# Moving three small operations of a fused attention kernel between VectorE, ScalarE and GpSimd

## The chip, the cores and the metric

The kernel runs on one core of a Trainium2 chip. The metric is the time of one execution on the device, in microseconds (us), as a median over several. The engines are named as in the profile: PE (TensorE's matmuls), PEld (its weight loads), DVE (VectorE), ACT (ScalarE), POOL (GpSimd) and SP (the queue that issues most DMAs).

## What is computed

One layer over x of shape (8, 512, 256): a layernorm, then x plus attention of it plus a mixture of experts of it. The part that matters here is the attention, with 16 heads of 64:

```python
q, k, v = split(xn @ qkv_w.T)                    # 16 heads of 64, 512 positions, 8 batches
q, k = rope(q), rope(k)
scores = einsum('bhqd,bhkd->bhqk', q, k) * SCALE
attn = softmax(scores - p * log1p(a * dist))     # p, a: one number per head
out = einsum('bhqk,bhkd->bhqd', attn, v)
y = x + out.reshape(...) @ out_w.T + experts(xn)
```

## The kernel before

Three stages follow each other: prepare (layernorm, routing, tables, weights), experts, and attention, which takes the last 960 us or so. The change is in attention alone. There the work goes in **quads**. One quad is a block of 128 query rows of one batch for a group of four heads; four quads (the four row blocks) make a **group**, four groups a batch, 8 batches: 128 quads, numbered n, and 32 groups, numbered g. Two quads make a **unit** of the context (the attention's output before the last projection): unit = n // 2, two in each group.

Every f32 matrix is handed to PE as two f16 parts, high and low, so nearly each tile needs a cast (high, mostly on ACT) and a subtraction (low = value - high, on DVE or POOL). In one quad:

- PE computes the scores of four heads into four PSUM tiles (scores, L1336), transposes the probabilities of two heads of the quad before (transposes, L1351), computes probabilities times values of two quads back (values, L1361), and does two **fills** (fill, L1294): pieces of the projections of a later group or of the output.
- DVE takes each head's scores, scales them, adds the bias strip and keeps the row's extreme value in neg_max (negate, L1203, four a quad: u = 0 to 3). In between it reads the fills, and behind the fourth negate it splits the transposed probabilities (pair_low, L1217). In every odd quad it divides the context by the sums of the rows into ctxt (read_context, L1223).
- ACT takes the exponentials (exponentials, L1095). Heads 0 and 1 (the pair that PE transposes) are taken as they are; heads 2 and 3 (the pair that a DMA transposes) are scaled by P_SCALE through the bias, for which `shift` (L1107) adds a constant to two elements of neg_max in each row, once all four negates are done. `scale_sums` (L1113) brings the sums of heads 0 and 1 to the same scale, once a unit. ACT also makes the high parts: turned_high, prob_high, and context_hi (L1118) from ctxt.
- POOL makes the low part of heads 2 and 3 (prob_low, L995, once a quad), rotates and splits queries and keys (multiply, rotate, low), and, in the groups j = 1 to 3 of a batch, gathers and combines the experts' rows (gather L1002, combine L1013).
- SP issues the DMA transposes: turn_probs (L933) once a quad, turn_context (L940) once a group, each behind a wait for the low part.

Each engine runs its instructions in the order in which they are written out (quad in each engine's block; on POOL group, L1022). Semaphores tie them together. Of those that the change touches: `negated` (each negate), `shifted`, `exp_done`, `sums_scaled`, `ctx_read` (ctxt is written), `ctx_hi`, `ctx_lo`. ctxt is a single tile. In the kernel before, DVE both writes it and, as context_lo (L1232), reads it last, so its own order keeps the two apart. DVE does context_lo behind the first negate of every even quad, for the unit that it read in the quad before.

PE's transposes(n) wait for pair_low(n - 1); PE's scores of the next quad wait for the negates of this one; the third and fourth exponentials wait for shift; prob_high, prob_low and the DMA transpose follow on these.

Of the kernel before, what the change touches and what calls it, by code (L numbers as in the profile page):

```python
# [18 lines left out]
ALU = mybir.AluOpType  # L19
# [5 lines left out]
NB, S, M = 8, 512, 256  # L25
# [799 lines left out]
def attention(nc, sem, x, out, xt_dram, xcur, x_loaded, expert_dram, source_dram, gate_dram, ident, wt, wot, trig,  # L825
# [8 lines left out]
    with ExitStack() as ctx:  # L834
# [46 lines left out]
        ctx_hi, ctx_lo, ctx_turned = sem("ctx_hi"), sem("ctx_lo"), sem("ctx_turned")  # L881
        filled, x_free = sem("filled"), sem("x_free")
        val_hi = sem("val_hi")
        shifted, sums_scaled = sem("max_shifted"), sem("sums_scaled")
        multiplied, rotated = sem("multiplied"), sem("rotated")
        parts_hi, parts_lo = sem("parts_hi"), sem("parts_lo")

# [20 lines left out]
        def wait(eng, s, v):  # L908

            if v > 0:  # L910
                eng.wait_ge(s, v)
# [63 lines left out]
        def _(pool):  # L975
# [7 lines left out]
            def rotate(F, w, fills):  # L983

                pool.wait_ge(x_free, fills)
                if w:
                    pool.wait_ge(multiplied, F)
                pool.wait_ge(parts_lo, 2 * F + w)
                nc.gpsimd.tensor_tensor(rot[:], prods[:, 0:2, :], prods[:, 2:4, :], ALU.add).then_inc(rotated, 1)  # L989
# [5 lines left out]
            def prob_low(n):  # L995
                if n < 0:
# [2 lines left out]
                nc.gpsimd.tensor_tensor(prob_parts[:, n % 2, 1], prob[:, (2 * n + 1) % 3], prob_parts[:, n % 2, 0],  # L999
                                        ALU.subtract).then_inc(prob_lo, 1)  # L1000

            def gather(b, half):  # L1002

                if half == 0:
                    pool.wait_ge(routes_loaded, 32 * b + 32)
                wait(pool, combined, 2 * b + half)
                for i in range(2):
                    nc.gpsimd.indirect_dma_start(
                        got[:, i, :], None, expert_dram[:, :],
                        bass.IndirectOffsetOnAxis(ap=source[:, 2 * half + i:2 * half + i + 1], axis=0),  # L1010
                        bounds_check=E * C - 1, oob_is_err=False).then_inc(gathered, 16)
# [10 lines left out]
            def group(b, j):  # L1022
                g = NG * b + j
                F = ahead(b, j)
                prob_low(4 * g)
                if b == 0 and j == 0:
                    combine(0, 1)
                if b < NB - 1 and j:
                    if j > 1:
                        combine(b + 1, j - 2)  # L1030
                    if j < 3:
                        gather(b + 1, j - 1)
                if F:
                    rotate(F, 0, fills_before(b, 8 * j) + 2)
                prob_low(4 * g + 1)
                if F:
                    multiply(F, fills_before(b, 8 * j) + 5)
                if F:
                    low(F, 0)
                prob_low(4 * g + 2)  # L1040
                if F:
                    rotate(F, 1, fills_before(b, 8 * j) + 6)
                prob_low(4 * g + 3)
                if F:
                    low(F, 1)

            gather(0, 0)
            rotate(1, 0, FIRST_FILLS.index((1, "qk", 1)) + 1)
# [6 lines left out]
            for b in range(NB):  # L1055
                for j in range(NG):
                    group(b, j)

        @block.scalar
        def _(act):  # L1060
# [43 lines left out]
                                     bias=neg_max[:, 2 * (s % 3) + q:2 * (s % 3) + q + 1], scale=-1.0,  # L1104
                                     accum_out=total).then_inc(exp_done, 1)

            def shift(n):  # L1107

                act.wait_ge(negated, 4 * n + 4)
                i = 2 * ((2 * n + 1) % 3)  # L1110
                nc.scalar.activation(neg_max[:, i:i + 2], neg_max[:, i:i + 2], ACT.Copy, bias=LOG_P_SCALE).then_inc(shifted, 1)

            def scale_sums(unit):  # L1113

                act.wait_ge(exp_done, 8 * unit + 6)
                nc.scalar.activation(sums[:, unit % 2, :, 0:2], sums_pe[:, unit % 2], ACT.Copy, scale=P_SCALE).then_inc(sums_scaled, 1)

            def context_hi(unit):  # L1118

                two = slice(2 * (unit % 2), 2 * (unit % 2) + 2)  # L1120
# [8 lines left out]
            def quad(n, b, q):  # L1129
                read_fill(b, 2 * q)  # L1130
                if n:
                    turned_high(n - 1)
                exponentials(n, 0)
                exponentials(n, 1)
                shift(n)
                if n % 2:
                    scale_sums(n // 2)
                exponentials(n, 2)
                read_fill(b, 2 * q + 1)
                exponentials(n, 3)  # L1140
                if n % 2 and n >= 3:
                    context_hi(n // 2 - 1)
                prob_high(n)
                if n % 2 and ahead(b, q // TPB):
                    high(ahead(b, q // TPB), n % 4 // 2)
                if q == 4 and b:
                    act.wait_ge(x_free, fills_before(b, 8))
                    act.dma_start(out[b - 1].rearrange("(t p) m -> p t m", p=P), yacc[:]).then_inc(y_stored, 16)
                if q == 8 and b < NB - 1:
                    act.wait_ge(x_free, fills_before(b, 16))  # L1150
                    load_residual(b + 1)
# [15 lines left out]
        def _(dve):  # L1167
# [49 lines left out]
            def pair_low(n):  # L1217
# [2 lines left out]
                                               scalar=P_SCALE, in1=pt_pe[:, n % 2, 0].rearrange("p q k c -> p q (k c)"),  # L1220
                                               op0=ALU.mult, op1=ALU.subtract).then_inc(turned_lo, 1)

            def read_context(unit):  # L1223

                dve.wait_ge(pv_done, 4 * unit + 4)
                dve.wait_ge(sums_scaled, unit + 1)
                nc.vector.reciprocal(rsum[:], sums[:, unit % 2].rearrange("p n u -> p (n u)")).then_inc(chain, 1)
                dve.wait_ge(chain, unit + 1)
                nc.vector.tensor_tensor(ctxt[:].rearrange("p (i d) -> p i d", d=D), ps_o[:].rearrange("p (i d) -> p i d", d=D),
                                        rsum[:].unsqueeze(2).to_broadcast([P, 8, D]), ALU.mult).then_inc(ctx_read, 1)  # L1230

            def context_lo(unit):  # L1232

                two = slice(2 * (unit % 2), 2 * (unit % 2) + 2)
                dve.wait_ge(ctx_hi, unit + 1)
                nc.vector.tensor_tensor(ctx_parts[:, 1, two].rearrange("p t c -> p (t c)"), ctxt[:],
                                        ctx_parts[:, 0, two].rearrange("p t c -> p (t c)"), ALU.subtract).then_inc(ctx_lo, 1)

            def quad(n, b, q):
                j, t = divmod(q, TPB)  # L1240
                if q:
                    read_fill(b, 2 * q - 1)
                elif b:
                    read_fill(b - 1, PAIRS - 1)
                negate(n, j, t, 0)
                if n % 2 == 0 and n >= 4:
                    context_lo(n // 2 - 2)
                negate(n, j, t, 1)
                negate(n, j, t, 2)
                read_fill(b, 2 * q)  # L1250
                negate(n, j, t, 3)
                if n % 2 and n >= 3:
                    read_context(n // 2 - 1)
                if n:
                    pair_low(n - 1)
# [25 lines left out]
            over_quads(quad)  # L1281
            read_fill(NB - 1, PAIRS - 1)
            pair_low(NB * QUADS - 1)
            context_lo(NB * QUADS // 2 - 2)
            read_context(NB * QUADS // 2 - 1)
            context_lo(NB * QUADS // 2 - 1)
            for i in range(2):
                read_y(NB - 1, 0, i, fills_before(NB - 1, PAIRS) + i)

# [142 lines left out]
```

## Time and profile before

| | us |
|---|---|
| median of 3 runs | 1314.49 (1299.93 to 1322.87) |
| the profiled execution | 1322.87 |
| its span, first to last instruction | 1321.1 |
| granted clock of PE, mean | 0.94 |
| instructions | 35412 |

The page gives each engine's busy time as a share of the span, the groups of instructions by line (count, mean duration, idle time before them and what ended it), and for the DMAs the time from issue to landing. ACT is busy 76% of the span and POOL 57%. The attention stage begins at about 360 us; ahead of it lie the stages that the change leaves alone. A duration in the trace counts from where the engine takes the instruction up, so an instruction that is held by something other than a semaphore shows as a longer one, not as idle time before it.

### The profile page before, as it was taken

How to read it: one execution, taken by the hardware profiler on the slowest of the kernel's cores; microseconds unless marked ns; L12 is line 12 of the kernel's file. 1: busy time of each engine (PE TensorE's matmuls, PEld its weight loads, DVE VectorE, ACT ScalarE, POOL GpSimd, SP SyncE). 2: the span in 40 equal slices, each digit the busy share in tenths (PEclk: the TensorE clock that was granted, in tenths of full speed). 3: DMA queues.
4: the chain of work that ended last, by engine and by line, in shares of the span. 5: the costliest groups of instructions: out<-in, count | busy, mean ns of one | idle time of the engine just before them, and what ended most of it. 6: DMA issues, size and time to landing. Idle time of an engine off the chain costs nothing.

```text
span 1321.1 us, 35412 instructions
## 1 busy us (share of the span) xinstructions
PE 1126.0 (85%) x14436; PEld 806.2 (61%) x14436; DVE 1099.0 (83%) x2125; ACT 1004.5 (76%) x1987; POOL 755.5 (57%) x417
## 2 busy tenths in 40 slices
PE   5630999997599898799989989897999998899984
PEld 5630888895266566466656666664666666566653
DVE  7864899994489798889878888889999898889883
ACT  2775788881288798589878988876898898789972
POOL 3045000001388777567776787776777878777631
PEclk9975999998899899899999999998999999999987
DMA  8625667661047466356665675564457566655654
GB/s 267 243 60 203 233 232 232 231 211 40 0 75 147 78 113 135 70 100 94 126 113 90 117 141 85 93 125 91 91 97 153 104 108 122 111 87 104 117 97 80
DMA packets 390289, 165.79 MB, mean 125 GB/s; under 512 B 340722, under 2 KB 380671, under 8 KB 390128
## 3 DMA queue, kind: packets, MB, share of 16 engines
q1 hardware_dynamic: 377856, 143.26, 50.7%
q0 software_dynamic: 4352, 12.41, 2.9%
q10 hardware_dynamic: 7920, 7.87, 1.9%
q8 instruction: 114, 1.87, 0.6%
q14 instruction: 47, 0.39, 0.1%
HBM read 58.79 MB, written 21.00 MB: 60 GB/s over the span
## 4 chain that ended last, share of the span: by engine, by line
PE 29%; DVE 18%; issue 11%; DMA 7%; ACT 6%; POOL 5%; another core or an unknown queue 0%; DVEq 0%; SPq 0%; POOLq 0%; ACTq 0%
DVE prob L1213 8%; PE ps_x L1302 7%; PE ps_s L1346 7%; PE ps_x L1312 5%; PE ps_t L1357 4%; PE ps_o L1377 4%; DVE prods L1179 3%; DMA ot<-ctx_parts 3%; DMA pt_dma<-prob_parts 2%; PE ps_x L1321 2%; ACT prob L1103 2%; POOL prob_parts L999 2%; DVE yacc L1190 2%; DMA res<-in_L_attn_x_dram 2%; ACT pt_pe L1087 1%
## 5 line engine op out<-in xcount | busy, mean ns | idle before, releaser
L999 POOL TENSOR_TENSOR prob_parts<-prob,prob_parts 128x1024 f16<-128x1024 f32 x128 | 276.1, 2157 | 230.7 <-ACT prob_parts L1093 230.4
L1103 ACT ACTIVATE prob<-prob,neg_max 128x512 f32<-128x512 f32 x512 | 364.3, 714 | 24.1 <-DVE neg_max L1213 22.0
L1213 DVE CUSTOM_DVE_ANT_0 prob<-ps_s,strips,score_scale 128x512 f32<-128x512 f32 x512 | 364.6, 745 | 17.9 <-PE ps_s L1346 13.7
L1346 PE MATMUL ps_s<-parts 32*128 32x512 f16 x3072 | 209.9, 396 | 13.3 <-DVE neg_max L1213 12.9
L1302 PE MATMUL ps_x<-xcur,wqkv_hi 128*128 128x512 f16 x512 | 163.6, 403 | 62.5 <-DVE prods L1179 33.1
L1219 DVE SCALAR_TENSOR_TENSOR pt_pe<-ps_t,pt_pe 128x1024 f16<-128x1024 f32 x128 | 155.8, 1218 | 30.5 <-ACT pt_pe L1087 30.5
L989 POOL TENSOR_TENSOR rot<-prods 128x1024 f32<-128x1024 f32 x62 | 146.7, 2366 | 17.3 <-DVE parts L1264 16.9
L1346 PEld LDWEIGHTS ps_s<-parts 32*128 32x128 f16 x3072 | 72.8, 96 | 128.3 <-issue 56.0
L1357 PEld LDWEIGHTS ps_t<-ident,prob 128*128 128x128 f32 x1024 | 112.3, 143 | 61.3 <-issue 40.3
L1357 PE MATMUL ps_t<-ident,prob 128*128 128x128 f32 x1024 | 142.7, 283 | 4.5 <-DVE pt_pe L1219 4.5
L993 POOL TENSOR_TENSOR parts<-rot,parts 128x1024 f16<-128x1024 f32 x62 | 137.3, 2214 | 6.3 <-ACT parts L1082 6.3
L1087 ACT ACTIVATE pt_pe<-ps_t 128x1024 f16<-128x1024 f32 x128 | 130.7, 1021 | 11.5 <-PE ps_t L1357 11.5
L1093 ACT CAST prob_parts<-prob 128x1024 f16<-128x1024 f32 x128 | 133.6, 1044 | 2.0
L1179 DVE TENSOR_TENSOR prods<-ps_x,trig 128x1024 f32<-128x1024 f32 x93 | 113.1, 1216 | 11.3 <-PE ps_x L1302 11.3
L1377 PE MATMUL ps_o<-val_hi,pt_dma 128*128 128x64 f16 x2048 | 112.4, 194 | 10.8 <-DMA pt_dma<-prob_parts 10.3
L626 POOL DMA_DIRECT2D expert_dram<-xa x16 | 11.5, 721 | 176.1 <-ACT xa L667 176.1
L1302 PEld LDWEIGHTS ps_x<-xcur,wqkv_hi 128*128 128x128 f16 x512 | 43.7, 100 | 111.2 <-DVE prods L1179 38.4
L1377 PE MATMUL ps_o<-val_hi,pt_pe 128*128 128x64 f16 x2048 | 110.5, 193 | 1.0 <-DVE pt_pe L1219 1.0
L1321 PE MATMUL ps_x<-wout_hi,ot 128*128 128x256 f16 x512 | 98.7, 281 | 12.1 <-DMA ot<-ctx_parts 11.1
L1377 PEld LDWEIGHTS ps_o<-val_hi,pt_pe 128*128 128x128 f16 x2048 | 103.4, 98 | 8.7 <-DVE pt_pe L1219 1.1
L1377 PEld LDWEIGHTS ps_o<-val_hi,pt_dma 128*128 128x128 f16 x2048 | 99.5, 98 | 11.6 <-DMA pt_dma<-prob_parts 9.6
L1377 PE MATMUL ps_o<-val_lo,pt_dma 128*128 128x64 f16 x1024 | 104.5, 194 | 0.1
(190 smaller groups left out, 2682.2 us busy)
## 6 DMA issues: line engine op xcount, KB each, us to landing
raw<-in_L_ffn_w_dram SPq DMA_DIRECT2D x32, 1024.0 KB, 6.9
xa<-in_L_attn_x_dram SPq DMA_DIRECT2D x8, 512.0 KB, 6.5
xt_dram<-xth SPq DMA_DIRECT2D x8, 512.0 KB, 5.1
slots_dram<-zeros SPq DMA_DIRECT2D x4, 1024.0 KB, 8.2
xa<-slots_dram SPq DMA_DIRECT2D x16, 256.0 KB, 5.3
expert_dram<-xa POOLq DMA_DIRECT2D x16, 256.0 KB, 6.5
xcur<-xt_dram SPq DMA_DIRECT2D x8, 512.0 KB, 4.6
res<-in_L_attn_x_dram ACTq DMA_DIRECT2D x8, 512.0 KB, 3.9
```

The source lines that it names most:

```text
L989: nc.gpsimd.tensor_tensor(rot[:], prods[:, 0:2, :], prods[:, 2:4, :], ALU.add).then_inc(rotated, 1)
L993: nc.gpsimd.tensor_tensor(parts[:, (2 * F + w) % 5, 1], rot[:], parts[:, (2 * F + w) % 5, 0], ALU.subtract).then_inc(parts_lo, 1)
L999: nc.gpsimd.tensor_tensor(prob_parts[:, n % 2, 1], prob[:, (2 * n + 1) % 3], prob_parts[:, n % 2, 0], ALU.subtract).then_inc(prob_lo, 1)
L1087: nc.scalar.activation(pt_pe[:, n % 2, 0].rearrange("p q k c -> p q (k c)"), ps_t[:], ACT.Copy, scale=P_SCALE).then_inc(turned_hi, 1)
L1103: nc.scalar.activation(prob[:, s % 3, q, :], prob[:, s % 3, q, :], ACT.Exp, bias=neg_max[:, 2 * (s % 3) + q:2 * (s % 3) + q + 1], scale=-1 ...
L1179: nc.vector.tensor_tensor(to[:, 2 * half:2 * half + 2, :], ps_x[:].unsqueeze(1).to_broadcast([P, 2, S]), table, ALU.mult).then_inc(x_free, 1)
L1213: nc.vector.tensor_tensor_reduce(prob[:, s % 3, q, :], ps_s[u][:], strips[:, HG * j + u, start:start + S], score_scale[:, 0:1], 3.0e38, AL ...
L1219: nc.vector.scalar_tensor_tensor(out=pt_pe[:, n % 2, 1].rearrange("p q k c -> p q (k c)"), in0=ps_t[:], scalar=P_SCALE, in1=pt_pe[:, n % 2 ...
L1302: last = nc.tensor.matmul(ps_x[:], wt[a][:, kt, c:c + P], xcur[:, x, kt, :], start=(m == 0), stop=(m == 3 * KT - 1))
L1346: last = nc.tensor.matmul(ps_s[h][:], parts[rows, 2 * F % 5, a, f, t * P:(t + 1) * P], parts[rows, (2 * F + 1) % 5, c, f, :], start=(i == ...
L1357: last = nc.tensor.transpose(ps_t[:, q, kt * P:(kt + 1) * P], prob[:, 2 * n % 3, q, kt * P:(kt + 1) * P], ident[:])
L1377: last = nc.tensor.matmul(ps_o[:, c:c + D], pt[:, n % 2, x, q, kt, :], val[a][:, g, kt, u * D:(u + 1) * D], start=(m == 0), stop=(m == 3 * ...
```

## The change

Three small operations change their engine, and a wait is added.

- `context_lo` goes from DVE to POOL, for unit 2g-1 behind rotate(F, 0) and ahead of prob_low(4g + 1), for unit 2g at the end of the group behind low(F, 1), and for the last unit at the very end.
- `shift` goes from ACT to DVE, as a tensor_scalar, behind the fourth negate of each quad and ahead of read_context and pair_low.
- `scale_sums` goes from ACT to DVE, as a tensor_scalar at the head of read_context; the semaphore sums_scaled becomes one more step of DVE's own chain.
- DVE now waits for ctx_lo of the unit before, in read_context, before it writes ctxt again.

```diff
+            def context_lo(unit):
+                if unit < 0:
+                    return
+                two = slice(2 * (unit % 2), 2 * (unit % 2) + 2)
+                pool.wait_ge(ctx_hi, unit + 1)
+                nc.gpsimd.tensor_tensor(ctx_parts[:, 1, two].rearrange("p t c -> p (t c)"), ctxt[:],
+                                        ctx_parts[:, 0, two].rearrange("p t c -> p (t c)"), ALU.subtract).then_inc(ctx_lo, 1)
...
                 if F:
                     rotate(F, 0, fills_before(b, 8 * j) + 2)
+                context_lo(2 * g - 1)
                 prob_low(4 * g + 1)
...
                 if F:
                     low(F, 1)
+                context_lo(2 * g)
...
-            def shift(n):
-
-                act.wait_ge(negated, 4 * n + 4)
-                i = 2 * ((2 * n + 1) % 3)
-                nc.scalar.activation(neg_max[:, i:i + 2], neg_max[:, i:i + 2], ACT.Copy, bias=LOG_P_SCALE).then_inc(shifted, 1)
-
-            def scale_sums(unit):
-
-                act.wait_ge(exp_done, 8 * unit + 6)
-                nc.scalar.activation(sums[:, unit % 2, :, 0:2], sums_pe[:, unit % 2], ACT.Copy, scale=P_SCALE).then_inc(sums_scaled, 1)
...
                 exponentials(n, 1)
-                shift(n)
-                if n % 2:
-                    scale_sums(n // 2)
                 exponentials(n, 2)
...
+            def shift(n):
+
+                dve.wait_ge(negated, 4 * n + 4)
+                i = 2 * ((2 * n + 1) % 3)
+                nc.vector.tensor_scalar(neg_max[:, i:i + 2], neg_max[:, i:i + 2], LOG_P_SCALE, None, ALU.add).then_inc(shifted, 1)
+
             def read_context(unit):
 
                 dve.wait_ge(pv_done, 4 * unit + 4)
-                dve.wait_ge(sums_scaled, unit + 1)
+                nc.vector.tensor_scalar(sums[:, unit % 2, :, 0:2], sums_pe[:, unit % 2], P_SCALE, None, ALU.mult).then_inc(chain, 1)
+                dve.wait_ge(chain, 2 * unit + 1)
                 nc.vector.reciprocal(rsum[:], sums[:, unit % 2].rearrange("p n u -> p (n u)")).then_inc(chain, 1)
-                dve.wait_ge(chain, unit + 1)
+                dve.wait_ge(chain, 2 * unit + 2)
+                wait(dve, ctx_lo, unit)
                 nc.vector.tensor_tensor(ctxt[:].rearrange("p (i d) -> p i d", d=D), ps_o[:].rearrange("p (i d) -> p i d", d=D),
                                         rsum[:].unsqueeze(2).to_broadcast([P, 8, D]), ALU.mult).then_inc(ctx_read, 1)
...
                 negate(n, j, t, 0)
-                if n % 2 == 0 and n >= 4:
-                    context_lo(n // 2 - 2)
                 negate(n, j, t, 1)
                 negate(n, j, t, 2)
                 read_fill(b, 2 * q)
                 negate(n, j, t, 3)
+                shift(n)
                 if n % 2 and n >= 3:
                     read_context(n // 2 - 1)
```

## Rows read from the trace of the kernel before

**Rows 1.** The page, busy us and share of the span.
```profile
PE 1126.0 (85%) x14436; PEld 806.2 (61%) x14436; DVE 1099.0 (83%) x2125; ACT 1004.5 (76%) x1987; POOL 755.5 (57%) x417
```

**Rows 2.** Busy us in two stretches: PE, PEld, DVE, ACT, POOL; PE's clock; DMA.
```profile
1043.40:1096.40 53.00, 52.59 (x787) 36.43 (x786) 49.19 (x99) 48.83 (x107) 41.75 (x20) 1.00 0.60 101
411.50:1242.00 830.50, 765.03 (x10977) 515.97 (x10977) 732.64 (x1373) 688.16 (x1485) 618.36 (x307) 0.97 0.59 107
```

**Rows 3.** Groups by line from 430 us: count, busy us, mean ns, idle before.
```profile
L1236 DVE TENSOR_TENSOR ctx_parts<-ctxt,ctx_parts 128x512 f16<-128x512 f32 x59 | 86.8, 1472 | 0.4 <-ACT ctx_parts L1124 0.4
...
L1111 ACT ACTIVATE neg_max<-neg_max 128x2 f32<-128x2 f32 x118 | 23.3, 198 | 33.0 <-DVE neg_max L1213 33.0
...
L1018 POOL TENSOR_TENSOR got<-got,gate_now 128x512 f32<-128x512 f32 x13 | 13.5, 1040 | 5.2 <-DMA res<-in_L_attn_x_dram 5.2
```

**Rows 4.** Timeline, DVE's context_lo and POOL: start us, duration us, engine, line.
```profile
412.13 0.69 DVE L1236 TENSOR_TENSOR ctx_parts<-ctxt,ctx_parts 128x512 f16<-128x512 f32 x1
...
443.27 2.13 POOL L999 TENSOR_TENSOR prob_parts<-prob,prob_parts 128x1024 f16<-128x1024 f32 x1 [1.95 <-ACT prob_parts L1093]
...
443.31 2.64 DVE L1236 TENSOR_TENSOR ctx_parts<-ctxt,ctx_parts 128x512 f16<-128x512 f32 x1
...
910.60 2.38 POOL L989 TENSOR_TENSOR rot<-prods 128x1024 f32<-128x1024 f32 x1
...
911.14 8.85 DVE L1236 TENSOR_TENSOR ctx_parts<-ctxt,ctx_parts 128x512 f16<-128x512 f32 x1
...
917.30 2.12 POOL L993 TENSOR_TENSOR parts<-rot,parts 128x1024 f16<-128x1024 f32 x1
...
1242.66 0.69 DVE L1236 TENSOR_TENSOR ctx_parts<-ctxt,ctx_parts 128x512 f16<-128x512 f32 x1
```

**Rows 5.** Timeline of an undisturbed group, DVE and POOL.
```profile
1043.46 0.69 DVE L1236 TENSOR_TENSOR ctx_parts<-ctxt,ctx_parts 128x512 f16<-128x512 f32 x1
...
1046.11 2.14 POOL L993 TENSOR_TENSOR parts<-rot,parts 128x1024 f16<-128x1024 f32 x1
...
1047.21 0.08 DVE L1213 DVE_READ_ACCUMULATOR2_ANT neg_max<- 128x1 f32 x1
...
1050.23 2.13 POOL L999 TENSOR_TENSOR prob_parts<-prob,prob_parts 128x1024 f16<-128x1024 f32 x1 [1.99 <-ACT prob_parts L1093]
...
1053.82 0.08 DVE L1213 DVE_READ_ACCUMULATOR2_ANT neg_max<- 128x1 f32 x1
...
1054.68 2.36 POOL L989 TENSOR_TENSOR rot<-prods 128x1024 f32<-128x1024 f32 x1
1058.50 2.14 POOL L999 TENSOR_TENSOR prob_parts<-prob,prob_parts 128x1024 f16<-128x1024 f32 x1 [1.46 <-ACT prob_parts L1093]
...
1060.17 0.09 DVE L1213 DVE_READ_ACCUMULATOR2_ANT neg_max<- 128x1 f32 x1
...
1066.48 0.08 DVE L1213 DVE_READ_ACCUMULATOR2_ANT neg_max<- 128x1 f32 x1
...
1067.12 2.37 POOL L989 TENSOR_TENSOR rot<-prods 128x1024 f32<-128x1024 f32 x1
...
1096.41 0.69 DVE L1236 TENSOR_TENSOR ctx_parts<-ctxt,ctx_parts 128x512 f16<-128x512 f32 x1
```

**Rows 6.** Single lines in earlier stages: durations ns min/median/max, first and last start.
```profile
L66 DVE TENSOR_SCALAR expo_e<-expo_e x16: 169/170/426, 122.7 to 294.4; 128x2 int32<-128x2 int32 x16
...
L352 DVE TENSOR_SCALAR xa<-xa,moments,sd x24: 399/444/639, 12.2 to 43.4; 128x256 f32<-128x256 f32 x24
...
L262 POOL TENSOR_SCALAR xa<-xa,moments,sd x8: 1284/1344/1407, 12.2 to 42.7; 128x256 f32<-128x256 f32 x8
...
L362 DVE TENSOR_SCALAR turns<-ang x1: 427/427/427, 45.9 to 45.9; 128x512 f32<-128x512 f32 x1
...
L405 DVE TENSOR_SCALAR coef<-coef x1: 175/175/175, 62.0 to 62.0; 128x16 f32<-128x16 f32 x1
...
L118 POOL DMA_INDIRECT slots_dram<-xa,scatter_to x32: 970/973/1734, 79.2 to 127.3; - x32
```

More of the change, by code:

```diff
@@ L883, in attention @@
         val_hi = sem("val_hi")
-        shifted, sums_scaled = sem("max_shifted"), sem("sums_scaled")
+        shifted = sem("max_shifted")
         multiplied, rotated = sem("multiplied"), sem("rotated")
@@ L1057, in _ @@
                     group(b, j)
+            context_lo(2 * NB * NG - 1)
         @block.scalar
@@ L1221, in pair_low @@
                                                op0=ALU.mult, op1=ALU.subtract).then_inc(turned_lo, 1)
+            def shift(n):
+                dve.wait_ge(negated, 4 * n + 4)
+                i = 2 * ((2 * n + 1) % 3)
+                nc.vector.tensor_scalar(neg_max[:, i:i + 2], neg_max[:, i:i + 2], LOG_P_SCALE, None, ALU.add).then_inc(shifted, 1)
             def read_context(unit):
                 dve.wait_ge(pv_done, 4 * unit + 4)
-                dve.wait_ge(sums_scaled, unit + 1)
+                nc.vector.tensor_scalar(sums[:, unit % 2, :, 0:2], sums_pe[:, unit % 2], P_SCALE, None, ALU.mult).then_inc(chain, 1)
+                dve.wait_ge(chain, 2 * unit + 1)
                 nc.vector.reciprocal(rsum[:], sums[:, unit % 2].rearrange("p n u -> p (n u)")).then_inc(chain, 1)
-                dve.wait_ge(chain, unit + 1)
+                dve.wait_ge(chain, 2 * unit + 2)
+                wait(dve, ctx_lo, unit)
                 nc.vector.tensor_tensor(ctxt[:].rearrange("p (i d) -> p i d", d=D), ps_o[:].rearrange("p (i d) -> p i d", d=D),
                                         rsum[:].unsqueeze(2).to_broadcast([P, 8, D]), ALU.mult).then_inc(ctx_read, 1)
[L1232 to L1237, printed above, removed]
             def quad(n, b, q):
@@ L1283, in _ @@
             pair_low(NB * QUADS - 1)
-            context_lo(NB * QUADS // 2 - 2)
             read_context(NB * QUADS // 2 - 1)
-            context_lo(NB * QUADS // 2 - 1)
             for i in range(2):
```

## The prediction

> **What bounds the kernel now.** I read the page's shares first, then the busy time of each engine in two stretches, then the groups by line, then the timeline of one group of four quads. The page has PE at 85% and DVE at 83% of the span [rows 1], so the shares do not name the bound. The stretches do. In an undisturbed one, two groups long, PE is busy 52.59 of 53.00 us at full granted clock, DVE 49.19 and POOL 41.75 [rows 2]. There PE is the bound and a group takes 26.5 us: context_lo of the same place starts at 1043.46 and at 1096.41, two groups later [rows 5]. Over 28 groups, from the context_lo at 412.13 to the one at 1242.66, a group takes 830.5/28 = 29.66 us [rows 4], and PE is busy only 765 of those 830.5 us [rows 2]. So about 3.2 us of each group is disturbance, 95 us in all. That is what a change in the small work of DVE and POOL can win back, and it can also add to it.
>
> One disturbance is the instruction that the change takes from DVE. context_lo (L1236) takes 0.69 us where nothing holds it, and 1472 ns on average over 59 of them [rows 3, 4]. The timeline shows why: at 443.31 it starts just after POOL's prob_low (443.27, 2.13 us) and takes 2.64 us, so that it ends 0.55 us after POOL's instruction; at 911.14 it starts under a run of four POOL tensor_tensors without a gap, the first at 910.60, the last from 917.30 to 919.42, and ends at 919.99 [rows 4]. So a DVE operation that needs what POOL holds waits to the end of POOL's tensor_tensor, and now and then to the end of a run of them.
>
> **The change part by part.**
>
> *DVE loses context_lo.* Its own cost is some 0.65 us, twice a group: 1.3 us. Its stalls are 1472 - 690 = 782 ns on average, 1.6 us a group, 46 us in the 59 [rows 3]. The other half of the 3.2 us is not its doing.
>
> *POOL gains it.* The nearest row is POOL's own tensor_tensor of the same size, 1040 ns (L1018) [rows 3]; I take 1.15, twice a group. The one for unit 2g stands behind low(F, 1), which ends at 1048.25; POOL then idles 1.99 us before prob_low at 1050.23 [rows 5], so it is hidden. The one for unit 2g-1 waits for ctx_hi, which ACT gives just before prob_high; POOL idles 1.46 us ahead of the prob_low at 1058.50 [rows 5], so prob_low comes 0.1 to 0.2 us late, and with it the DMA transpose of the probabilities behind it in SP's queue. Where POOL also combines and gathers and comes late, it costs its full 1.15; there is one such group in each of 7 batches: at most 8 us in all. turn_context in SP's queue, which waits for ctx_lo, keeps its place to 0.5 us. DVE's new wait for ctx_lo, before it overwrites ctxt, is met early: unit 2g-1 is due on POOL at about 1058.7, and the next read_context starts after the negate of 1066.48 [rows 5]. Queued behind that wait are pair_low and the next negates, on which PE's transposes and scores wait; the cover is over 7 us, so I count nothing.
>
> *ACT loses shift and scale_sums.* 128 operations of 198 ns [rows 3] and 64 of about the same: 1.2 us a group. ACT is not the bound; I count no gain.
>
> *DVE gains shift and the scaling of the sums*, 128 and 64 tensor_scalar over two and four f32 elements, SBUF to SBUF. Where nothing holds one of 128x2 it takes 0.17 us [rows 6], with the gap behind it 0.20: 6 x 0.20 = 1.2 us a group. The plain work of DVE stays as it was: 49.19/2 = 24.6 us a group, less 1.3, plus 1.2, is 24.5.
>
> The question is whether these small operations also wait for POOL. A tensor_scalar takes 175 ns over 16 elements and 427 ns over 512 [rows 6], 0.51 ns an element; DVE's tensor_tensor of 512 takes 690, so it runs at about half that rate. The single-source form thus moves two elements at a time, and needs a second way in and out, as a second input does. That two elements are enough for it is seen at L66, 128x2: 169 ns alone and up to 426 in a stretch in which POOL issues its indirect DMAs (L118, 970 ns each, the last at 127.3) [rows 6]. The bound from below: beside POOL's tensor_scalar of 128x256 (1.28 to 1.41 us) the six of L352 passed, none over 639 ns where one alone takes 399, a wait of 0.24 us [rows 6]. The bound from above: context_lo beside POOL's tensor_tensor of 1024 elements [rows 4]. POOL's work in this stage is nearly all of that kind, so the upper row is the nearer one, and I take it: they wait to the end of POOL's current instruction.
>
> The Trainium skill (SBUF — State Buffer, Who interferes with whom) says that a VectorE operation in a 2-port mode, tensor_scalar among them, and a GpSimd operation shut each other out for a whole instruction. The row of context_lo agrees; that of L352 does not, since six passed under two POOL instructions. By the rule the sum below stands, by L352 the change is a gain.
>
> **The sum for a group.** shift follows the fourth negate and stands ahead of pair_low. In an undisturbed group the fourth negates end at about 1047.29, 1053.90, 1060.26 and 1066.56, and POOL's current instruction at 1048.25, 1054.7, 1060.64 and 1067.15 [rows 5]: waits of 0.96, 0.8, 0.38 and 0.6, together 2.75 us. The scaling of the sums comes just behind the second and the fourth shift, when POOL has gone on to its next instruction: rotate at 1067.12, 2.37 us, all of it; behind the second shift rotate at 1054.68, 2.36 us, if POOL combined before, else nothing, so half. Together 3.5 us. DVE's group is then 24.5 + 2.75 + 3.5 = 30.8 us, above PE's 26.3: DVE becomes the bound. Of the 1.6 us of other disturbances I keep 1: 31.8. With a longer group POOL is busy a smaller share of it, (20.9 + 2.3)/31.8 = 73% against 79% in [rows 2], which takes 0.5 off the 6.25 us of waits: 31.3 against 29.66, +1.65 us, over 30 groups +50 us. What lies ahead of the first group and the tail behind the last stay.
>
> The profiled execution took 1322.87 us (span 1321.1), 8.4 above the median of 1314.49. 1322.9 + 50 = 1373, less 8.4: I predict **1364 us**.
>
> **The rivals.**
>
> *The small operations slip through*, held 0.24 us at most, as in L352. Then context_lo's stalls go, 46 us, less 8 on POOL in the late groups: 1314 - 38 = 1276 us. For it speaks that L352 is the only row in which the same operation of DVE meets a computing POOL; against it that POOL's instruction there was a tensor_scalar over 256 elements. It decides if the mean shift takes under 0.3 us. Chance 0.2.
>
> *They wait, but DVE had the time.* If the scaling of the sums finds POOL idle (no second wait), DVE's group is 24.5 + 2.75 = 27.3 us, above PE's 26.3 but under today's 29.66; with the 1.6 us of other disturbances 28.9, and with some loss at pair_low up to 30.4: -23 to +22 us, 1292 to 1337. Chance 0.15.
>
> *They lose the hand-over.* At 911.14 POOL went on three times while DVE waited [rows 4]. Each such loss is another 2.1 us or more. One lost in each group is 63 us, 1427; two are 1490. Chance 0.1 for more than 1430.
>
> *The forecast*, one instruction waited for at nearly each place, has the remaining 0.55, with its own range of 1341 to 1430.
>
> **How the numbers follow.** About 2% is what a measurement can tell here (the three times shown differ by 1.8%), so the edges are 1288 and 1341. Slower: 0.55 + 0.1 = 0.65. Same: 0.15. Faster: 0.2. The range takes in the forecast and the second rival and reaches into the first: 1280 leaves out about 0.12 below, 1435 about 0.08 above.
>
> **What would show it.** The mean duration of shift on DVE: 0.7 us or more by the forecast, under 0.3 by the first rival. The scaling of the sums in the fourth quad: over 2 us. DVE's busy share becomes the highest of the engines and PE's waits for pair_low (L1219) grow; a group takes 31 to 32 us. POOL's context_lo takes about 1.15 us. The prediction is wrong if shift's duration stays near 0.2 us, or if it is long and a group still takes under 30 us, because DVE idled there anyway.

## The result

The changed kernel takes 1367.87 us in the median of 4 runs (1359.71 to 1370.12), the kernel before 1312.35 (1299.93 to 1322.87): a ratio of 1.0445, with a 95% interval of 1.0353 to 1.0539. It is slower, and 3.9 us from the number on record. How much of that is the mechanism that was forecast, and how much is errors that made up for each other, is told below.

| us | before | after |
|---|---|---|
| median | 1312.35 | 1367.87 |
| profiled execution | 1322.87 | 1375.83 |
| its span | 1321.1 | 1374.1 |
| a group of four quads, mean of 28 | 29.66 | 31.49 |
| DVE, share of the span | 83% | 88% |

The page of the changed kernel: the shares, and three groups by line (count, busy us, mean ns, idle time before and what ended it). They answer to [rows 1] and [rows 3].

```profile
PE 1116.9 (81%) x14436; PEld 816.4 (59%) x14436; DVE 1208.9 (88%) x2253; ACT 980.7 (71%) x1795; POOL 822.6 (60%) x481
...
L1114 ACT ACTIVATE prob<-prob,neg_max 128x512 f32<-128x512 f32 x512 | 364.3, 716 | 152.0 <-DVE neg_max L1224 151.3
...
L1352 PE MATMUL ps_t<-ident,prob 128*128 128x128 f32 x1024 | 152.1, 296 | 112.4 <-DVE pt_pe L1216 111.6
...
L1224 DVE TENSOR_SCALAR neg_max<-neg_max 128x2 f32<-128x2 f32 x128 | 196.1, 1532 | 4.4
```

L1224 is shift on DVE: an operation on two elements that takes 1532 ns on average. Of its 196.1 us, 128 x 0.17 = 22 are its own; 174 are waits. Two things stand behind it: ACT's third exponential (151 us of idle time ended by it) and, behind pair_low (L1216), PE's transposes, 112 us against 4.5 before.

The new instructions by line: duration in ns, minimum/median/maximum, and first and last start.

```profile
L1224 DVE TENSOR_SCALAR neg_max<-neg_max x128: 168/676/8971, 363.8 to 1343.9; 128x2 f32<-128x2 f32 x128
...
L1229 DVE TENSOR_SCALAR sums<-sums_pe x64: 155/156/407, 383.0 to 1356.1; 128x4 f32<-128x4 f32 x64
...
L1007 POOL TENSOR_TENSOR ctx_parts<-ctxt,ctx_parts x64: 1152/1163/1180, 390.4 to 1358.0; 128x512 f16<-128x512 f32 x64
```

shift is held nearly everywhere (112 of the 128 take over 0.25 us); the scaling of the sums never was for more than 0.25 us; context_lo on POOL takes its plain 1.16 us.

The stretches, with the columns of [rows 2]: one group without a combine, and 28 groups.

```profile
861.90:891.20 29.30, 26.61 (x395) 18.23 (x394) 27.53 (x55) 23.88 (x48) 21.89 (x11) 1.00 0.54 92
417.80:1299.50 881.70, 761.48 (x10977) 527.33 (x10976) 835.49 (x1485) 668.31 (x1317) 671.49 (x362) 0.96 0.55 101
```

DVE is busy 835 of 881.7 us (95%) where it was 733 of 830.5 (88%), while PE's work is the same 761 us in a longer stretch. DVE is now the busiest engine, and much of its busy time is waiting. Even a group without a combine and without a long wait is now 29.3 us for 26.5.

DVE's timeline in that group, the rows that answer to the four fourth negates of [rows 5], and behind them POOL's timeline of the same stretch.

```profile
865.85 0.67 DVE L1224 TENSOR_SCALAR neg_max<-neg_max 128x2 f32<-128x2 f32 x1
...
872.46 1.24 DVE L1224 TENSOR_SCALAR neg_max<-neg_max 128x2 f32<-128x2 f32 x1
873.62 0.16 DVE L1229 TENSOR_SCALAR sums<-sums_pe 128x4 f32<-128x4 f32 x1
...
879.18 0.43 DVE L1224 TENSOR_SCALAR neg_max<-neg_max 128x2 f32<-128x2 f32 x1
...
886.76 1.68 DVE L1224 TENSOR_SCALAR neg_max<-neg_max 128x2 f32<-128x2 f32 x1
888.36 0.16 DVE L1229 TENSOR_SCALAR sums<-sums_pe 128x4 f32<-128x4 f32 x1
```
```profile
864.37 2.13 POOL L993 TENSOR_TENSOR parts<-rot,parts 128x1024 f16<-128x1024 f32 x1
866.46 1.15 POOL L1007 TENSOR_TENSOR ctx_parts<-ctxt,ctx_parts 128x512 f16<-128x512 f32 x1
...
871.33 2.35 POOL L989 TENSOR_TENSOR rot<-prods 128x1024 f32<-128x1024 f32 x1
...
877.45 2.14 POOL L999 TENSOR_TENSOR prob_parts<-prob,prob_parts 128x1024 f16<-128x1024 f32 x1
...
886.06 2.36 POOL L989 TENSOR_TENSOR rot<-prods 128x1024 f32<-128x1024 f32 x1
```

Start and duration added, each shift ends 0.02 us behind POOL's current instruction: 866.52 and 866.50; 873.70 and 873.68; 879.61 and 879.59; 888.44 and 888.42. The scaling of the sums follows in the same gap and is done in 0.16 us.

Where POOL runs on without a gap, shift waits for the run. The same two views in a late group, in which POOL has combined and gathered:

```profile
813.56 8.95 DVE L1224 TENSOR_SCALAR neg_max<-neg_max 128x2 f32<-128x2 f32 x1
```
```profile
812.55 2.36 POOL L989 TENSOR_TENSOR rot<-prods 128x1024 f32<-128x1024 f32 x1
814.86 1.16 POOL L1007 TENSOR_TENSOR ctx_parts<-ctxt,ctx_parts 128x512 f16<-128x512 f32 x1
815.98 2.12 POOL L999 TENSOR_TENSOR prob_parts<-prob,prob_parts 128x1024 f16<-128x1024 f32 x1
818.07 2.34 POOL L980 TENSOR_TENSOR prods<-proj,trig 128x1024 f32<-128x1024 f32 x1
820.37 2.11 POOL L993 TENSOR_TENSOR parts<-rot,parts 128x1024 f16<-128x1024 f32 x1
825.22 2.14 POOL L999 TENSOR_TENSOR prob_parts<-prob,prob_parts 128x1024 f16<-128x1024 f32 x1 [2.74 <-ACT prob_parts L1104]
```

The shift ends at 822.51, with the fifth of these POOL instructions (L993, 822.48; the first was running when it came), behind which POOL had to wait for ACT. Fourteen of the 128 shifts take over 3 us, all of them third quads, in the second and third group of each batch but the last: 103 us in all.

How the waits reach PE is seen in the chain of work of another group of 29.3 us. Each step is what the next one waited for; DVE's steps are negate (prob), shift (neg_max) and pair_low (pt_pe), and PE's transposes (ps_t) follow.

```profile
745.52 0.66 DVE prob L1210
...
746.22 1.25 DVE neg_max L1224
...
748.51 1.14 DVE pt_pe L1216
...
749.70 1.09 PE ps_t L1352 x8
...
759.31 0.66 DVE prob L1210
...
760.01 2.20 DVE neg_max L1224
...
763.35 1.23 DVE pt_pe L1216
...
764.62 0.66 PE ps_t L1352 x4
```

Between the two passes the chain runs through PE's work. The shifts of the second and the fourth quad are on it, where the scaling, the reciprocal and read_context also stand between shift and pair_low; those of the first and third are not. Without their own 0.17 us the two waits are 3.1 us, and the group is 2.8 us longer than one of the kernel before.

### The profile page after: what moved, and what is told of

The parts are those of the page before. It is cut to its first block, busy times and chain, and to the rows that moved or that the text cites. A ratio compares the mean times of both kernels' runs of the same rounds, so it can differ in the third digit from the quotient of the medians.

```text
span 1374.1 us, 35411 instructions
## 1 busy us (share of the span) xinstructions
PE 1116.9 (81%) x14436; PEld 816.4 (59%) x14436; DVE 1208.9 (88%) x2253; ACT 980.7 (71%) x1795; POOL 822.6 (60%) x481
## 4 chain that ended last, share of the span: by engine, by line
PE 31%; DVE 22%; issue 10%; POOL 6%; DMA 5%; ACT 2%; POOLq 0%; DVEq 0%; SPq 0%; ACTq 0%
PE ps_x L1297 8%; PE ps_t L1352 7%; DVE neg_max L1224 5%; DVE pt_pe L1216 5%; PE ps_x L1316 5%; DVE prob L1210 5%; PE ps_o L1372 4%; PE ps_s L1341 4%; DMA ot<-ctx_parts 3%; PE ps_x L1307 2%; DMA res<-in_L_attn_x_dram 2%; DVE yacc L1187 2%; POOL prob_parts L999 2%; POOL rot L989 2%; DVE val_lo L1167 1%
## 5 line engine op out<-in xcount | busy, mean ns | idle before, releaser
L1210 DVE CUSTOM_DVE_ANT_0 prob<-ps_s,strips,score_scale 128x512 f32<-128x512 f32 x512 | 359.3, 743 | 3.4 <-PE ps_s L1341 3.3
L1352 PE MATMUL ps_t<-ident,prob 128*128 128x128 f32 x1024 | 152.1, 296 | 112.4 <-DVE pt_pe L1216 111.6
L1352 PEld LDWEIGHTS ps_t<-ident,prob 128*128 128x128 f32 x1024 | 119.8, 150 | 171.3 <-DVE pt_pe L1216 160.3
L1224 DVE TENSOR_SCALAR neg_max<-neg_max 128x2 f32<-128x2 f32 x128 | 196.1, 1532 | 4.4
L1341 PE MATMUL ps_s<-parts 32*128 32x512 f16 x3072 | 190.1, 376 | 0.7 <-DVE neg_max L1210 0.6
L1297 PE MATMUL ps_x<-xcur,wqkv_hi 128*128 128x512 f16 x512 | 156.3, 388 | 34.1 <-ACT proj L1076 17.8
L1216 DVE SCALAR_TENSOR_TENSOR pt_pe<-ps_t,pt_pe 128x1024 f16<-128x1024 f32 x128 | 155.4, 1214 | 6.2 <-ACT pt_pe L1098 6.2
L993 POOL TENSOR_TENSOR parts<-rot,parts 128x1024 f16<-128x1024 f32 x62 | 132.3, 2134 | 6.3 <-ACT parts L1093 6.3
L1341 PEld LDWEIGHTS ps_s<-parts 32*128 32x128 f16 x3072 | 68.4, 93 | 98.2 <-issue 38.3
L1316 PE MATMUL ps_x<-wout_hi,ot 128*128 128x256 f16 x512 | 109.9, 301 | 11.5 <-DMA ot<-ctx_parts 10.6
L1372 PE MATMUL ps_o<-val_lo,pt_pe 128*128 128x64 f16 x1024 | 104.6, 194 | 0.0
```

The costliest lines, as they stand in the source:

```text
L1210: nc.vector.tensor_tensor_reduce(prob[:, s % 3, q, :], ps_s[u][:], strips[:, HG * j + u, start:start + S], score_scale[:, 0:1], 3.0e38, AL ...
L1216: nc.vector.scalar_tensor_tensor(out=pt_pe[:, n % 2, 1].rearrange("p q k c -> p q (k c)"), in0=ps_t[:], scalar=P_SCALE, in1=pt_pe[:, n % 2 ...
L1224: nc.vector.tensor_scalar(neg_max[:, i:i + 2], neg_max[:, i:i + 2], LOG_P_SCALE, None, ALU.add).then_inc(shifted, 1)
L1297: last = nc.tensor.matmul(ps_x[:], wt[a][:, kt, c:c + P], xcur[:, x, kt, :], start=(m == 0), stop=(m == 3 * KT - 1))
L1316: last = nc.tensor.matmul(ps_x[:, i * M:(i + 1) * M], ot[:, x, 2 * k + i, kt, :], wot[a][:, 2 * g + kt, :], start=(m == 0), stop=(m == 5))
L1341: last = nc.tensor.matmul(ps_s[h][:], parts[rows, 2 * F % 5, a, f, t * P:(t + 1) * P], parts[rows, (2 * F + 1) % 5, c, f, :], start=(i == ...
```

## The experiments

Each is compared with the kernel before on the same chip; the ratio has its 95% interval. Three questions: is it shift's wait that costs, or POOL's new work or the plain work on DVE; which forms wait; and how long.

### One part back, or one part alone

e1: shift goes back to ACT, the rest stays as changed.

```diff
@@ DVE
-                shift(n)
@@ ACT
                 exponentials(n, 1)
+                shift(n)
                 exponentials(n, 2)
```

> The changed kernel with shift alone back on ACT; context_lo stays on POOL and the scaling of the sums on DVE. Theory (shift's waits for POOL, 174 us of DVE time over 128 of them, are the loss): the whole loss goes, and the stalls of context_lo are gone too, so the time falls below the kernel before: 1270 to 1290 us, groups near 26.5 us where POOL does not combine. Rival A (POOL's extra 64 operations of 1.16 us and their place in its order are the loss): the time stays above 1340. Rival B (any small tensor_scalar on DVE waits for POOL, the scaling of the sums too): its 64 then show 1 us and more on average, 60 us of stalls, and the time is 1300 to 1320. By the theory alone the mean of the 64 is open: in the changed kernel they came right behind shift, when POOL had just been waited for; here they meet POOL at any point.

1321.32 us, ratio 1.0062 (1.0018 to 1.0106): the loss is gone, the gain did not come. The theory missed by 31 us, and rival B came out (1 us over its range): the 64 scalings of the sums, which had taken 156 ns in the changed kernel, are now held.

```profile
L1230 DVE TENSOR_SCALAR sums<-sums_pe x64: 165/901/3128, 384.6 to 1303.4; 128x4 f32<-128x4 f32 x64
```

From 430 us on their mean is 1115 ns. One of them beside POOL's rotate, in DVE's and in POOL's timeline:

```profile
889.92 2.35 DVE L1230 TENSOR_SCALAR sums<-sums_pe 128x4 f32<-128x4 f32 x1
```
```profile
889.89 2.36 POOL L989 TENSOR_TENSOR rot<-prods 128x1024 f32<-128x1024 f32 x1
```

So in the changed kernel this operation was of the waiting kind as well, but shift, one instruction ahead of it, had already brought DVE to a seam in POOL's work.

e4: in the kernel before, context_lo alone goes to POOL.

```diff
@@ POOL, group(b, j)
                     rotate(F, 0, fills_before(b, 8 * j) + 2)
+                context_lo(2 * g - 1)
                 prob_low(4 * g + 1)
...
                     low(F, 1)
+                context_lo(2 * g)
@@ DVE
-                if n % 2 == 0 and n >= 4:
-                    context_lo(n // 2 - 2)
...
+                wait(dve, ctx_lo, unit)
                 nc.vector.tensor_tensor(ctxt[:]...
```

> The kernel before with context_lo alone moved to POOL; shift and the scaling of the sums stay on ACT. Theory: DVE loses 1.3 us of work and 1.6 us of stalls a group and gains nothing; 1268 to 1290 us, within 1% of e1_shift_on_act, from which it differs only by 64 small operations on DVE. Rival A: 1340 or more. Rival C (the disturbances of the kernel before come from POOL's late combine and gather, and context_lo's stalls only show them): 1305 to 1320, as before.

1267.74 us, ratio 0.9671 (0.9601 to 0.9740): this part of the change is a gain of 45 us, and POOL's extra work is not the loss. The bound on e1 did not hold (54 us lie between the two, not 1%), for the reason just shown. In an undisturbed group PE is busy for all of the 26.40 us, and the chain of work stays on PE throughout; DVE is busy for 23.48 of them (27.53 of 29.30 after the change):

```profile
914.20:940.60 26.40, 26.37 (x396) 18.25 (x394) 23.48 (x48) 24.50 (x55) 22.10 (x12) 1.00 0.54 103
```

e3: in the kernel before, shift alone goes to DVE.

```diff
@@ DVE
                 negate(n, j, t, 3)
+                shift(n)
@@ ACT
-                shift(n)
```

> The kernel before with shift alone moved to DVE; context_lo stays on DVE, the scaling of the sums on ACT. Theory: shift waits as in the changed kernel (mean 1.2 to 1.7 us), and context_lo still has its own waits: 1365 to 1400 us, at or above the changed kernel. Rival A (POOL's extra work is the loss): 1310 to 1330.

1421.39 us, ratio 1.0864 (1.0775 to 1.0953): beyond the range that the theory gave, 108 us for shift alone. Two rows by line:

```profile
L1220 DVE TENSOR_SCALAR neg_max<-neg_max x128: 168/171/7707, 359.6 to 1390.8; 128x2 f32<-128x2 f32 x128
...
L1235 DVE TENSOR_TENSOR ctx_parts<-ctxt,ctx_parts x64: 681/2484/9010, 381.7 to 1403.7; 128x512 f16<-128x512 f32 x64
```

Half of the shifts pass at 171 ns, and their mean is 0.75 us where the theory had 1.2 to 1.7. But the median of context_lo went from 689 to 2484 ns: each wait on DVE moves the next one to another point of POOL's work, and here context_lo is held in 37 of 64 cases. The waits of both add up to 172 us, as much as shift's 174 in the changed kernel, and yet e3 is 54 us slower. How much of that is context_lo's plain 44 us, which are still on DVE, and how much the place of the waits was not taken apart.

e6: the changed kernel with the scaling of the sums alone back on ACT.

```diff
@@ DVE, read_context
-                nc.vector.tensor_scalar(sums[:, unit % 2, :, 0:2], sums_pe[:, unit % 2], P_SCALE, None, ALU.mult).then_inc(chain, 1)
+                dve.wait_ge(sums_scaled, unit + 1)
@@ ACT
                 exponentials(n, 1)
+                if n % 2:
+                    scale_sums(n // 2)
```

(The counts on `chain` go back to one step a unit.)

> The changed kernel with the scaling of the sums alone back on ACT; shift stays on DVE. Theory: behind shift the scaling finds POOL just waited for (median 156 ns in the changed kernel), so that taking it away gives back only its plain 0.2 us twice a group: 1355 to 1368 us, against 1321 to 1268 for the same step where shift is not on DVE. Rival (each of the two costs its own 50 us or so, and they add): 1310 to 1320.

1337.48 us, ratio 1.0191 (1.0101 to 1.0281). Between the two: 30 us come back, where the theory allowed 13, which is the plain work of 64 x 0.2 us. The rest is again where the waits fall:

```profile
L1231 DVE TENSOR_SCALAR neg_max<-neg_max x128: 168/875/9157, 365.6 to 1310.8; 128x2 f32<-128x2 f32 x128
```

The typical shift is longer than in the changed kernel (875 ns for 676), yet only 8 of them are over 3 us (70 us in all) instead of 14 (103). The gain lies in two places, by the groups measured from one second quad to the next: the second group of a batch, 31.9 us in the changed kernel, now takes 28.4 on average and loses the hand-over in one batch of seven; the fourth, 29.3, takes 27.8. The third stays at 35.8 and the first at 29.26.

### The form that waits

e2: shift as two operations on one element.

```diff
-                nc.vector.tensor_scalar(neg_max[:, i:i + 2], neg_max[:, i:i + 2], LOG_P_SCALE, None, ALU.add).then_inc(shifted, 1)
+                for k in range(i, i + 2):
+                    last = nc.vector.tensor_scalar(neg_max[:, k:k + 1], neg_max[:, k:k + 1], LOG_P_SCALE, None, ALU.add)
+                    last.then_inc(shifted, 1)
```

(ACT's wait on `shifted` counts the two steps.)

> The changed kernel with shift as two tensor_scalars of 128x1 in place of one of 128x2; nothing else differs. Theory (two elements are split over two ways into SBUF and so need what POOL holds; one element cannot be split): each takes about 154 ns (the 128x1 of the prepare stage took 154) and never waits; DVE gains 0.2 us a quad over the plain shift, and the time falls to 1270 to 1295 us, near that of e1_shift_on_act. Rival (a DVE instruction that both reads and writes SBUF waits for POOL whatever its size): the first of the two waits as shift did, 1.5 us on average, and the time stays at 1365 to 1390.

1339.47 us, ratio 1.0209 (1.0133 to 1.0286). The mechanism came out (142 to 155 ns each), the time did not (1270 to 1295 by the theory):

```profile
L1225 DVE TENSOR_SCALAR neg_max<-neg_max x256: 142/150/155, 366.8 to 1313.4; 128x1 f32<-128x1 f32 x128
...
L1231 DVE TENSOR_SCALAR sums<-sums_pe x64: 158/1346/3161, 385.5 to 1325.3; 128x4 f32<-128x4 f32 x64
```

Not one of the 256 is held, in a stage in which POOL is busy 78% of the time. With shift no longer waiting, the scaling of the sums waits in its place, as in e1.

e5: both cut to one element, the sums as four.

```diff
+                for k in range(4):
+                    last = nc.vector.tensor_scalar(sums[:, unit % 2, k // 2, k % 2:k % 2 + 1], sums_pe[:, unit % 2, k // 2, k % 2:k % 2 + 1],
+                                                   P_SCALE, None, ALU.mult)
+                    last.then_inc(chain, 1)
```

(shift is as in e2, and the counts on `chain` follow the new steps.)

> The changed kernel with every tensor_scalar that it adds to DVE cut to one element: shift as two, the scaling of the sums as four. The results so far (one-element shift 142 to 155 ns and never held; the scaling of the sums held for 60 us where shift does not precede it) say that only the form of two and more elements waits. Theory: none of the 512 instructions is over 0.2 us; DVE carries 8 x 0.18 + 8 x 0.18 = 2.9 us a group of plain work in place of 1.2, so it is at 26 us a group, level with PE: 1280 to 1300 us, above the 1268 of e4 and below the 1339 of e2. Rival (the scaling of the sums costs e1 its 53 us over e4 by its place on DVE ahead of the context, not by its wait): 1320 or more.

1271.48 us, ratio 0.9683 (0.9595 to 0.9770), a little under the range given. All parts of the change are in it, on the engines where the change put them, and DVE runs 512 small operations in place of 192; it is 96 us faster than the changed kernel and 46 faster than the one before.

```profile
L1225 DVE TENSOR_SCALAR neg_max<-neg_max x256: 142/150/156, 364.5 to 1242.1; 128x1 f32<-128x1 f32 x128
...
L1232 DVE TENSOR_SCALAR sums<-sums_pe x256: 140/144/155, 383.2 to 1254.5; 128x1 f32<-128x1 f32 x128
```

Of these 512, 416 lie wholly within a running tensor_tensor of POOL. That settles the cause of the loss: not the engine, not the count, not POOL's work, but the wait of the tensor_scalars with two and four elements. It is a matter of the form and not of the number of elements alone, as a row of the kernel before shows: DVE's reciprocal over eight elements, SBUF to SBUF, is never held, though 48 of the 64 lie within a tensor_tensor of POOL.

```profile
L1227 DVE RECIPROCAL rsum<-sums x64: 195/203/204, 382.3 to 1303.9; 128x8 f32<-128x8 f32 x64
```

The rows also agree with the Trainium skill (SBUF — State Buffer, Who interferes with whom), by which only VectorE operations in a 2-port mode or with two SBUF inputs contend with GpSimd. In which mode an operation ran, the trace does not tell.

e10: shift in its one-element form on DVE, the scaling of the sums on ACT.

> context_lo on POOL, shift on DVE in its one-element form, the scaling of the sums on ACT. It differs from e5_all_one_element by 0.75 us of plain DVE work in each unit and from e4_context_lo_alone_on_pool by ACT's 128 shifts (25 us). Theory (nothing on DVE is held by POOL; DVE and ACT both have room, PE at 26.2 to 26.6 us a group is the bound): 1262 to 1272 us, no more than 0.5% from either. Rival (ACT's plain work is on the path that sets the pace, so that taking shift off it pays): under 1255.

1269.42 us, ratio 0.9704 (0.9635 to 0.9773), as expected: with nothing held, 25 us of ACT's or DVE's plain work more or less do not show. PE sets the pace: in an undisturbed group of e10 it is busy 26.19 of 26.20 us.

e11 is e4 in more rounds:

> e4_context_lo_alone_on_pool once more, in more rounds and on the same chip as e10, to rank the two: 1262 to 1272 us, a ratio to the kernel before of 0.960 to 0.972.

1269.42 us again, ratio 0.9723 (0.9670 to 0.9777), at the upper edge of what was expected. e4, e5 and e10 can't be told apart; each beats both kernels, and e4 has the fewest instructions.

### How long it waits

e7: POOL's tensor_tensors of 1024 elements as two of 512, in the changed kernel. The edit is of one kind at all four places; this is rotate:

```diff
-                nc.gpsimd.tensor_tensor(rot[:], prods[:, 0:2, :], prods[:, 2:4, :], ALU.add).then_inc(rotated, 1)
+                for k in range(2):
+                    last = nc.gpsimd.tensor_tensor(rot[:, k, :], prods[:, k, :], prods[:, 2 + k, :], ALU.add)
+                last.then_inc(rotated, 1)
```

> The changed kernel with each of POOL's tensor_tensors of 128x1024 in the attention (prob_low, rotate, low, multiply) written as two of 128x512, the same elements in all. Theory (DVE is held for the length of POOL's current instruction): shift's shorter waits, those under 3 us, fall by half, from a median of 0.68 us to 0.3 to 0.45; more seams give more hand-overs, so the long ones (14 over 3 us, 103 us in all) fall too: 1315 to 1350 us. Rival D (POOL keeps what it holds for as long as it has work, and gives it up only when it must wait): the long ones stay as they are, and the time stays within 1% of 1368.

1363.37 us, ratio 1.0415 (1.0313 to 1.0516), within 0.4% of the changed kernel, as rival D said, against the theory's 1315 to 1350.

```profile
L1231 DVE TENSOR_SCALAR neg_max<-neg_max x128: 168/584/9524, 363.7 to 1328.8; 128x2 f32<-128x2 f32 x128
...
L1236 DVE TENSOR_SCALAR sums<-sums_pe x64: 154/162/1895, 382.8 to 1341.4; 128x4 f32<-128x4 f32 x64
```

The median fell from 676 to 584 ns, not by half, and the longest wait is longer than before, across nine POOL instructions (1.14 to 1.28 us each) instead of five. A seam between POOL's instructions is a chance for DVE, not a right. And the scaling of the sums, which went through behind shift, now meets the next half in 21 of 64 cases. Against rival D, the long waits did not all stay: 8 shifts are over 3 us (74 us in all) for 14 (103). In shift and the scaling together DVE waits 149 us for 175, and POOL is busy 709 us over 28 groups for 673, as two halves cost more than one whole; that the time stays is the balance of these, and was not taken apart.

e8 and e9: POOL waits for the third quad's shift before low(F, 0), or already before multiply.

```diff
@@ e8
+                    pool.wait_ge(shifted, 4 * g + 3)
                     low(F, 0)
@@ e9
+                    pool.wait_ge(shifted, 4 * g + 3)
                     multiply(F, fills_before(b, 8 * j) + 5)
```

> The changed kernel with one wait more on POOL: its low(F, 0) in each group waits until the third quad's shift is done. In the changed kernel the third quad's shift takes 3.48 us on average and up to 8.97, the others 0.65 to 1.19: POOL there runs from one instruction into the next. Theory (the hand-over is lost where POOL's next instruction is ready): with the wait POOL's queue is empty when shift comes, the third quad's mean falls under 1.2 us, no shift takes over 3 us, and of the 103 us in those some 60 to 80 come back on DVE: 1300 to 1335 us. Rival (the long waits are hidden behind POOL's own lateness, which the wait makes worse): 1360 to 1390.

1343.69 us, ratio 1.0243 (1.0140 to 1.0345): 24 us back, less than forecast. The third quad's mean is 2.05 us, not under 1.2, because in seven late groups the run ahead of low(F, 0) was long enough by itself.

> As e8, with the wait one instruction earlier on POOL: ahead of multiply, which comes before low(F, 0). In e8 seven shifts of the third quad, one in each group in which POOL combines late, still took 5 to 6.9 us, across rotate, context_lo, prob_low and multiply, all of them ahead of e8's wait. Theory: with multiply behind the wait the longest shift ends with prob_low and falls to 5 us or under, the third quad's mean to 1.5 us or under, and the time to 1320 to 1343. Rival (the long waits only stand in for POOL's lateness, which the stage has anyway): within 1% of e8's 1344, or above it.

1351.58 us, ratio 1.0324 (1.0252 to 1.0397). The longest waits for each, by line:

```profile
L1225 DVE TENSOR_SCALAR neg_max<-neg_max x128: 168/731/6886, 363.5 to 1314.3; 128x2 f32<-128x2 f32 x128
```
```profile
L1225 DVE TENSOR_SCALAR neg_max<-neg_max x128: 169/679/4579, 368.8 to 1329.2; 128x2 f32<-128x2 f32 x128
```

The maxima (8971, 6886, 4579 ns) follow the place of POOL's wait just as the theory has it: DVE gets its turn when POOL has to stop. The time does not follow them. e9 has the least shift time of the three (mean from 430 us on 1231 ns, against 1368 in e8 and 1564), and is no faster than e8 (the intervals overlap), as its rival said. In the profiled executions the third group of a batch, where the longest waits lie, falls from e8's 33.6 to 32.3 us, but the three others grow: 30.0 to 31.4, 29.3 to 29.8, 29.3 to 30.0. By which link POOL's wait costs that much there stays open.

## Why the prediction was right, and where it was not

**What bounds the kernel** was read rightly: PE at 26.5 us a group, and 3.2 us of disturbance, of which context_lo's stalls were a part. e4, which takes 46 us of stalls and 44 us of plain work (64 x 0.69) from DVE, gains 45 us. Of the two it is the stalls that counted: e5 carries 75 us more plain work on DVE than e4 and is 4 us slower.

**The choice between the two bounds** was the heart of it, and was right: the small tensor_scalar waits to the end of POOL's tensor_tensor, as context_lo did, and does not slip through as L352 did beside POOL's tensor_scalar. The measured mean of shift, 1.53 us, is over the 0.7 named as the mark; DVE became the busiest engine; PE's waits for pair_low grew from 4.5 to 112 us; a group takes 31.5 us, and 31.3 had been worked out; context_lo on POOL takes 1.16 us for 1.15.

**The scaling of the sums** was the step that failed: "when POOL has gone on to its next instruction", 3.5 us a group, over 2 us in the fourth quad. It took 156 ns. The rows at 886.76 and 888.36 show the error: shift ends with POOL's instruction, and the next DVE operation starts 0.08 us before shift's end, ahead of POOL's next one. What was right is that this form waits (e1, e2: 1.1 to 1.3 us each); its place behind shift hid that.

**The waits of shift** were too small: 2.75 us a group by "POOL's current instruction", 174/32 = 5.4 measured. In the undisturbed group they are 4.02 - 4 x 0.17 = 3.3 us, and the 114 shifts that are not long wait 74 us, which would be 2.6 a group for all 128: near enough. The fourteen lost hand-overs add some 92 us to that, 2.9 us a group. They had been a rival of their own, at 0.1 and with a price beyond the forecast; they came in two groups of each of seven batches.

**DVE's busy time is not the group.** The sum took DVE as the bound, so that a group is as long as DVE's work and waits, with 1 us for other disturbances. In the undisturbed group DVE is busy 27.53 of 29.30 us and PE 26.61: neither is full, and the length is that of the chain through both. Over the 28 groups the measured terms are 24.4 us of plain DVE work (24.5 forecast), 5.4 of waits (6.25, less 0.5) and 1.65 idle (the 1 us).

So 31.3 and 31.5 agree for reasons that were half wrong, and the 0.3% of the time is luck. The sign is not safe from that either: without the 3.5 us of the scaling the same sum gives about 28 us a group, under the 29.66 of the kernel before, and would have forecast a gain.

**The rival that DVE had the time** had its condition met, as the scaling found no second wait, and its price, -23 to +22 us, missed the measured +55. DVE's busy time grew by 103 us over the 28 groups; 52 of them came out of its idle time (98 to 46 us), the other 51 made the groups longer.

**POOL's extra work** was taken as hidden but for 8 us. e4, in which POOL has that work and the time falls by 45 us, agrees with it; the 8 us by themselves were not measured.

## What to carry to other kernels

Before a small operation is moved to VectorE beside a busy GpSimd, ask which form it has. Here a tensor_scalar on two or four SBUF elements, and a tensor_tensor with two SBUF inputs, were held until GpSimd's tensor_tensor ended, and now and then until several had; their price was what was left of GpSimd's instructions, not their own length. One-element tensor_scalars cost 0.15 us each and never waited; two of them are dearer than one on two elements that nothing holds (0.30 us for 0.17) and far cheaper than shift's mean of 1.53. And judge such a wait by what it does in its place: taking one away moves the next into GpSimd's work, so change all of them, then measure.

## What was not expected of the hardware

- Four f32 elements in one tensor_scalar are held (mean 1115 ns in e1), one element is not (max 156 ns in 512 of them). The two-element form takes 168 ns at best, the one-element form 142 to 155.
- DVE may lose the seam between two of GpSimd's instructions several times running: 8.97 us across five, 9.52 us across nine half as long. In no trace did it stay out where GpSimd had to wait for a semaphore. Which seams it wins was not settled: the same pair, prob_low then multiply, gave way at 879.59 and did not at a wait that began at 907.37. In the changed kernel that seam gave way in all 16 cases in which shift had come 0.40 to 0.65 us ahead of it, and in none of the 14 in which it had come 1.17 us or more ahead. But that alone is not the rule: in e3 context_lo got through from prob_low to low in 29 of 29 cases, most of them 2.0 us ahead, and in the changed kernel the seam from rotate to context_lo was lost in all 7 cases at 1.36 to 1.38 us.
- The pace of an undisturbed group with such a wait is exact, 29.26 us again and again in the changed kernel and in e6 alike, though DVE's busy time in it is 27.5 and PE's 26.6: neither is full, and the chain shown above runs through both. What PE would gain from a shorter wait in the second quad alone, or the fourth, was not tried.
